# LayerNorm's eps and sign moved from VectorE to ScalarE, four rows of B spread by TensorE, and a new order

**Profiler page.** One profiled execution on the slowest core, in us unless ns is written; L12 is line 12 of the kernel. 1 busy time (PEld: TensorE's weight loads), 2 busy tenths in 40 slices (PEclk: granted clock), 3 DMA queues, 4 the chain that ended last, 5 costly groups with the idle time before them and its releaser, 6 DMA issues. The chain is left out here.

```text
span 497.2 us, 6912 instructions; the slowest of 8 cores (487.8 to 497.2 us)
## 1 busy us (share of the span) xinstructions
PE 427.2 (86%) x1941; PEld 297.3 (60%) x1941; DVE 391.4 (79%) x767; ACT 346.8 (70%) x751; POOL 332.2 (67%) x498
## 2 busy tenths in 40 slices
PE   2699999999999998999998998797778768787755
PEld 2598999978864645667665766363333336354524
DVE  0314451761999999999999999999998999997663
ACT  0124425358889785979799795878768998876465
POOL 0000011412487898999867869998979999988883
PEclk9989999999999999999999999899969989858656
DMA  7995101006960003850003930000445000000001
GB/s 204 208 185 157 58 1 57 1 0 158 274 251 1 1 3 105 174 167 0 2 0 117 314 167 2 1 0 5 144 134 167 0 2 0 15 15 1 21 0 50
DMA packets 18120, 39.30 MB, mean 79 GB/s; under 512 B 3633, under 2 KB 13521, under 8 KB 17986
## 3 DMA queue, kind: packets, MB, share of 16 engines
q1 hardware_dynamic: 16354, 38.65, 27.7%
q10 hardware_dynamic: 1728, 0.21, 0.6%
HBM read 37.45 MB, written 1.40 MB: 78 GB/s over the span
## 5 line engine op out<-in xcount | busy, mean ns | idle before, releaser
L1268 POOL TENSOR_TENSOR ssm_mem<-ssm_mem 128x448 f32<-128x448 f32 (+1 forms) x192 | 177.9, 945 | 26.5 <-ACT ssm_mem L896 14.4
L699 PE MATMUL bank<-ssm_mem,ident 128*128 128x448 f32 (+1 forms) x384 | 166.1, 547 | 29.2 <-POOL ssm_mem L1268 21.6
L1125 DVE TENSOR_TENSOR_SCAN ssm_mem<-bank,ssm_mem 128x452 f32<-128x452 f32 (+1 forms) x192 | 179.8, 964 | 1.7 <-ACT bank L883 0.7
L699 PEld LDWEIGHTS bank<-ssm_mem,ident 128*128 128x128 f32 x384 | 69.4, 202 | 93.6 <-POOL ssm_mem L1268 60.1
L883 ACT ACTIVATE bank<-ssm_mem,amat 128x448 f32<-128x448 f32 (+1 forms) x192 | 108.5, 579 | 12.4 <-DVE ssm_mem L1125 10.1
L1113 DVE TENSOR_TENSOR ssm_mem<-bank,ssm_mem 128x448 f32<-128x448 f32 (+1 forms) x156 | 82.3, 547 | 2.4 <-ACT bank L890 1.3
L1212 POOL TENSOR_TENSOR small<-small,nhalf 112x2 f32<-112x2 f32 (+1 forms) x24 | 17.6, 734 | 65.5 <-DVE small L1053 65.5
L1257 POOL TENSOR_TENSOR ssm_mem<-ssm_mem 128x448 f32<-128x448 f32 (+1 forms) x36 | 36.5, 1014 | 7.9 <-PE bank L699 6.2
L643 PE MATMUL bank<-xT,wfi 96*128 96x224 f32 (+1 forms) x192 | 35.8, 335 | 1.8 <-ACT xT L817 1.4
L672 PE MATMUL bank<-xT,winp 96*128 96x448 f32 (+1 forms) x96 | 36.6, 511 | 0.2 <-DVE xln L1079 0.2
L883 ACT ACT_TABLE_LOAD x28 | 35.9, 1283 | 0.5
(11 more groups left out here) (154 smaller groups left out, 711.0 us busy)
## 6 DMA issues: line engine op xcount, KB each, us to landing
ssm_mem<-rows_scratch SPq DMA_DIRECT2D x16, 896.0 KB, 12.8
ssm_mem<-rows_scratch SPq DMA_DIRECT2D x16, 672.0 KB, 5.4
front_mem<-in_xt SPq DMA_DIRECT2D x6, 672.0 KB, 8.3
out_tiles<-h SPq DMA_DIRECT2D x6, 168.0 KB, 2.1
ssm_mem<-in_q_in SPq DMA_DIRECT2D x1, 768.0 KB, 18.7
front_mem<-in_xt SPq DMA_DIRECT2D x2, 336.0 KB, 14.1
ssm_mem<-in_x0t SPq DMA_DIRECT2D x1, 588.0 KB, 6.4
wtok<-in_w_tok SPq DMA_DIRECT2D x1, 576.0 KB, 7.3
```

The lines of the kernel that those rows point to most:

```text
L699: pe.matmul(images(bank[:, YBANK, :], s), ident[:], carried(st[:, i % STBUF, :], s)[:, :, 1:], start=n == 0, stop=n == N - 1).then_inc(sem ...
L1125: dve.tensor_tensor_scan(st[:, i % STBUF, 0:n], bank[:, i % RATES, 0:n], st[:, i % STBUF, 0:n], 0.0, ALU.mult, ALU.add).then_inc(sems[name ...
L1268: pool.tensor_tensor(part, part, images(bc[:, 1, n, :], s), ALU.mult).then_inc(sems[name], 1)
```

**Timings so far.**

| what | us |
|---|---|
| time, median of 3 runs (lowest, highest) | 497.46 (496.41, 498.51) |
| the profiled execution, its own time | 498.97 |
| its span, first to last instruction, slowest core | 497.2 |
| busy: TensorE, VectorE, ScalarE, GpSimd | 427.2, 391.4, 346.8, 332.2 |
| `minus`, eps, VectorE (small, small_b) | 8.2, 3.6 |
| `minus`, sign, VectorE (small, small_b) | 3.7, 1.2 |

**Computes.**

```python
def _layernorm(x, axis=-1, eps=1e-05):
    m = jnp.mean(x, axis=axis, keepdims=True)
    v = jnp.var(x, axis=axis, keepdims=True)
    return (x - m) / jnp.sqrt(v + eps)
...
# mixer: I = 384 channels, N = 16 states, R = 48
ssm_p = jnp.einsum('bis,ei->bse', h, x_proj_w)
ts, Bm, Cm = jnp.split(ssm_p, [R, R + N], axis=-1)
dt = jax.nn.softplus(jnp.einsum('bsr,ir->bsi', ts, dt_proj_w) + dt_proj_b)
...
dA = jnp.exp(A[None, :, None, :] * dt[:, :, :, None])
dBu = dt[:, :, :, None] * Bm[:, None, :, :] * h[:, :, :, None]
def step(state, xs):
    dA_t, dBu_t, C_t = xs
    state = dA_t * state + dBu_t
    y = jnp.einsum('bin,bn->bi', state, C_t)
    return (state, y)
...
h = _L0_tok_ref(x, L0_tok_W)
h = h + _L0_attn_ref(_layernorm(h, axis=-1), ...)
h = h + _L0_ffn_ref(_layernorm(h, axis=-1), ...)
h = h + _L1_attn_ref(_layernorm(h, axis=-1), ...)
h = h + _L1_ffn_ref(_layernorm(h, axis=-1), ...)
```

**Change tried.**

- `minus` of all four LayerNorms, two small instructions for each pair, goes from VectorE to ScalarE. The eps is now a bias read from a small tensor that GpSimd sets at the start.
- In the first stretch, rows 0 to 3 of B aren't loaded back from HBM. TensorE multiplies with one column of the identity, copied across (`spread`), so that one row stands on all partitions of a bank, and ScalarE copies it to where the load would have put it (`brow0`), four times each. The seven other loads of that stretch stay, and C's first one is now the first.
- The table `AT` is made anew, for all streams.

```diff
 def rows_steps(s):
-    return [("rows", s, k) for k in range(2 * NB)]
+    return [("rows", s, k) for k in range(s == 0, 2 * NB)]
+
+def spread_steps():
+    return [step for n in range(ROWS) for step in (("spread", n), ("brow0", n))]
...
 AT = dict(
...
-    quant=[50, 99, 215, 259, 74, 121, 166, 179, 181, 197, 204, 205, 206, 207, 208, 273],
+    quant=[83, 109, 170, 178, 89, 115, 200, 206, 209, 222, 227, 229, 230, 249, 250, 251],
+    spread=[262, 266, 268, 273, 294, 309, 295, 311],
...
-    mixer0=[238, 240, 246, 252, 239, 244, 247, 253, 241, 245, 248, 254, 255, 256, 297, 263, 275, 417, 426, 420, 430],
+    mixer0=[234, 237, 240, 253, 235, 238, 241, 254, 236, 239, 243, 255, 256, 257, 284, 263, 271, 267, 272, 469, 510],
-    rows0=[299, 300, 323, 364, 377, 391, 421, 436],
+    rows0=[285, 286, 287, 288, 289, 290, 291],
...
         def row_ready(s, which, n):
-            return row_loaded[2 * (n // ROWS) + which], 16 * (s + 1)
+            if s == 0 and which == 0 and n < ROWS:
+                return done("brow0", n)
+            return row_loaded[2 * (n // ROWS) + which], 16 * (s + (which == 1 or n >= ROWS))
+
+        def tables_read():
+
+            return [done("qw", 1, 2), done("m", J - 2), done("arow", J * NR - 1), done("brow", J * NR - 1), done("rate0")]
...
+                elif name == "spread":
+
+                    n, = key
+                    ready(name, n)
+                    pe.wait_ge(*done("ts", 0))
+                    pe.matmul(ps(name, n)[:, 0:width(0)], ident[0:PROWS, BROW + n:BROW + n + 1].to_broadcast([PROWS, 128]), tsT[0:PROWS, 0:width(0)],
+                              start=True, stop=True).then_inc(sems[name], 1)
...
+                elif name in ("minus1", "minus2", "minus3", "minus4"):
+
+                    g, p = key
+                    of, to = (aggr_b, small_b) if name == "minus4" else (aggr, small)
+                    act.wait_ge(*done(f"aggr{name[5]}", g, p))
+                    act.wait_ge(*done("nhalf"))
+                    act.activation(pair(VAR, p, to), of[:, slice(*PAIRS[p]), 1], ACT.Identity, bias=eps[:, 0:1])
+                    act.activation(pair(MINUS, p, to), of[:, slice(*PAIRS[p]), 0], ACT.Copy, scale=-1.0).then_inc(sems[name], 1)
...
+                elif name == "brow0":
+
+                    n, = key
+                    act.wait_ge(*done("spread", n))
+                    if n == 0:
+                        for w in tables_read():
+                            act.wait_ge(*w)
+                    act.activation(bc[:, 0, n, 0:width(0)], ps("spread", n)[:, 0:width(0)], ACT.Copy).then_inc(sems[name], 1)
...
-                elif name in ("minus1", "minus2", "minus3", "minus4"):
-
-                    g, p = key
-                    of, to = (aggr_b, small_b) if name == "minus4" else (aggr, small)
-                    dve.wait_ge(*done(f"aggr{name[5]}", g, p))
-                    dve.tensor_scalar(pair(VAR, p, to), of[:, slice(*PAIRS[p]), 1], LN_EPS, None, ALU.add)
-                    dve.tensor_scalar(pair(MINUS, p, to), of[:, slice(*PAIRS[p]), 0], -1.0, None, ALU.mult).then_inc(sems[name], 1)
```

More of the change, by code:

```diff
@@ L157, in streams @@
 def streams():
-    found = dict(setup=setup_steps(), quant=quant_steps())
+    found = dict(setup=setup_steps(), quant=quant_steps(), spread=spread_steps())
     for g in range(NG):
@@ L199 @@
-    scan11=[827, 828, 820, 819, 840, 844, 856, 861, 829, 838, 846, 854, 872, 878, 839, 864, 848, 867, 873, 884, 863, 865, 858, 868, 885, 887, 870, 866, 849, 874, 886, 888, 871, 869, 852, 875, 889, 890, 879, 880, 877, 896, 906, 915, 883, 881, 894, 898, 919, 920, 900, 901, 895, 903, 925, 934, 904, 902, 907, 909, 926, 935, 910, 905, 913, 916, 936, 957, 917, 911, 914, 922, 939, 958, 929, 923, 918, 938, 941, 965, 930, 931, 921, 944, 951, 970, 945, 946, 940, 950, 953, 986, 947, 948, 943, 966, 971, 987, 988, 1286, 1303],
@@ L200 @@
-    scan12=[952, 962, 973, 961, 969, 977, 996, 1006, 974, 963, 972, 984, 997, 1007, 975, 992, 983, 994, 1016, 1019, 981, 999, 995, 1003, 1024, 1028, 993, 1001, 989, 1004, 1025, 1036, 1000, 1008, 991, 1021, 1039, 1040, 1010, 1009, 1022, 1030, 1042, 1046, 1015, 1012, 1023, 1032, 1044, 1047, 1027, 1026, 1034, 1041, 1060, 1069, 1049, 1050, 1043, 1051, 1068, 1070, 1056, 1052, 1037, 1057, 1078, 1079, 1059, 1058, 1053, 1067, 1081, 1090, 1062, 1065, 1054, 1083, 1089, 1100, 1063, 1066, 1074, 1084, 1091, 1101, 1071, 1073, 1087, 1094, 1102, 1120, 1072, 1095, 1098, 1106, 1110, 1132, 1133, 1291, 1294],
@@ L205 @@
-    scan21=[1234, 1253, 1268, 1258, 1269, 1272, 1293, 1309, 1270, 1259, 1273, 1280, 1295, 1310, 1271, 1265, 1275, 1281, 1302, 1324, 1276, 1290, 1298, 1301, 1314, 1335, 1277, 1289, 1307, 1311, 1332, 1336, 1279, 1308, 1316, 1321, 1333, 1337, 1305, 1315, 1327, 1328, 1348, 1365, 1312, 1319, 1330, 1340, 1353, 1379, 1322, 1331, 1339, 1343, 1360, 1380, 1329, 1347, 1350, 1351, 1362, 1385, 1341, 1345, 1357, 1374, 1387, 1388, 1344, 1349, 1372, 1392, 1400, 1411, 1356, 1368, 1377, 1401, 1404, 1429, 1358, 1395, 1398, 1413, 1416, 1438, 1373, 1383, 1417, 1425, 1435, 1439, 1410, 1396, 1419, 1426, 1437, 1440, 1450, 1466],
@@ L206 @@
-    scan22=[1399, 1414, 1422, 1418, 1424, 1431, 1457, 1461, 1427, 1421, 1433, 1444, 1459, 1463, 1432, 1430, 1436, 1446, 1460, 1464, 1434, 1442, 1448, 1452, 1462, 1465, 1445, 1447, 1451, 1455, 1467, 1483, 1453, 1449, 1469, 1478, 1479, 1485, 1456, 1473, 1475, 1480, 1482, 1486, 1471, 1474, 1488, 1495, 1498, 1505, 1477, 1476, 1489, 1497, 1499, 1512, 1481, 1470, 1491, 1507, 1509, 1520, 1496, 1492, 1502, 1517, 1526, 1540, 1500, 1494, 1503, 1528, 1533, 1541, 1508, 1504, 1527, 1532, 1534, 1550, 1519, 1506, 1535, 1544, 1545, 1552, 1529, 1518, 1539, 1546, 1547, 1579, 1531, 1536, 1548, 1557, 1567, 1582, 1588, 1591],
@@ L211 @@
-    scan31=[1655, 1661, 1664, 1668, 1677, 1682, 1694, 1704, 1667, 1669, 1679, 1684, 1700, 1708, 1690, 1688, 1683, 1693, 1710, 1721, 1696, 1697, 1695, 1698, 1711, 1722, 1703, 1701, 1691, 1714, 1715, 1734, 1705, 1702, 1699, 1717, 1725, 1739, 1706, 1718, 1716, 1719, 1726, 1745, 1730, 1729, 1735, 1737, 1744, 1746, 1733, 1732, 1736, 1738, 1760, 1761, 1741, 1740, 1724, 1743, 1764, 1783, 1749, 1753, 1747, 1756, 1766, 1785, 1750, 1754, 1748, 1757, 1773, 1794, 1752, 1755, 1769, 1777, 1795, 1799, 1759, 1758, 1776, 1778, 1796, 1801, 1771, 1762, 1765, 1779, 1800, 1811, 1784, 1803, 1791, 1816, 1828, 1829, 1833, 1841, 1867],
@@ L212 @@
-    scan32=[1774, 1793, 1786, 1804, 1805, 1820, 1835, 1846, 1802, 1818, 1814, 1827, 1838, 1861, 1822, 1819, 1826, 1840, 1842, 1865, 1823, 1821, 1809, 1852, 1863, 1866, 1824, 1849, 1830, 1856, 1864, 1879, 1851, 1850, 1831, 1868, 1872, 1880, 1853, 1858, 1847, 1869, 1890, 1899, 1877, 1876, 1862, 1886, 1897, 1901, 1878, 1885, 1874, 1893, 1903, 1904, 1882, 1891, 1871, 1907, 1913, 1941, 1883, 1892, 1894, 1908, 1930, 1944, 1889, 1895, 1905, 1918, 1931, 1945, 1900, 1919, 1909, 1929, 1933, 1956, 1915, 1920, 1924, 1937, 1938, 1959, 1921, 1927, 1932, 1948, 1953, 1972, 1955, 1942, 1952, 1961, 1968, 1974, 1980, 1989, 1993],
+    setup=[79, 3, 0, 1, 2, 4, 6, 7, 11, 15, 13, 16, 18, 21, 25, 26, 20, 36, 24, 53, 22, 28, 54, 57, 59, 23, 35, 37, 46, 38, 40, 39, 50, 55, 61, 43, 58, 56, 63, 60, 71, 62, 64, 69, 76, 65, 66, 70, 77, 67, 73, 74, 78, 68, 82, 75, 80, 84, 85, 88, 90, 95, 96, 116, 125, 91, 97, 98, 92, 101, 102, 126, 127, 94, 104, 105, 106, 108, 110, 128, 136, 107, 111, 112, 117, 119, 120, 134, 140, 118, 121, 122, 129, 131, 137, 139, 143, 130, 132, 138, 133, 135, 141, 142, 144, 151, 161, 173, 153, 195, 205],
@@ new lines @@
+    quant=[83, 109, 170, 178, 89, 115, 200, 206, 209, 222, 227, 229, 230, 249, 250, 251],
+    spread=[262, 266, 268, 273, 294, 309, 295, 311],
+    front00=[8, 9, 10, 12, 14, 27, 29, 34, 41, 44, 49, 100, 145, 148, 149, 154, 155, 156, 157, 158, 162, 169, 171, 180, 186, 181, 188, 183, 189, 192, 193, 204, 207, 208, 210, 211, 212, 215, 217],
+    back00=[1263, 1265, 1276, 1282, 1285, 1326, 1333, 1344, 1349, 1353, 1373, 1380, 1389, 1426, 1446, 1459, 1488, 1505, 1525, 1548, 1557, 1583, 1584, 1655, 1667, 1695, 1697, 1700, 1725, 1750, 1726, 1770, 1774, 1786, 1849, 1855, 1878, 1880, 1882, 1883, 2117],
@@ new lines @@
+    front01=[17, 19, 42, 45, 47, 51, 52, 72, 86, 99, 103, 146, 147, 150, 159, 160, 163, 164, 175, 177, 179, 182, 185, 190, 194, 191, 196, 197, 198, 201, 202, 219, 220, 223, 224, 225, 226, 231, 232],
+    back01=[1266, 1277, 1287, 1301, 1317, 1336, 1348, 1364, 1365, 1414, 1417, 1434, 1437, 1473, 1485, 1594, 1610, 1633, 1733, 1757, 1759, 1775, 1803, 1841, 1763, 1801, 1818, 1825, 1845, 1846, 1842, 1865, 1869, 1875, 1885, 1900, 1904, 1905, 1940, 1943, 2118],
+    front02=[48, 81, 93, 113, 114, 123, 124, 167, 184, 199, 213, 216, 228, 244, 246, 247, 248, 252, 259, 261, 264, 269, 274, 318, 327, 333, 337, 334, 347, 382, 384, 385, 394, 397, 404, 411, 417, 440, 473],
@@ new lines @@
```

(51 more changed lines are left out.)

33 lines of the change are left out of this document (removed).

**After the run.** New time over old: 0.9928, so faster.

The kernel took 494.79 us (median of 16 runs) against 497.95 us of the kernel before, timed beside it; the ratio is 0.9928 with a 95% interval of 0.9904 to 0.9951, so by the ratio it is 0.72% or 3.6 us faster. The profiled execution took 496.01 us, its slowest core spans 494.2 us (core 0).

The account below looks back on a forecast made before the run. The prediction took VectorE to bound the kernel while the scans run. It summed 7 (eps) + 1 (sign) - 3 (waits) + 3 (earlier first scan) = 8 us, so 489.5 us, with a range of 481 to 501 us.

Parts of the forecast that it names:

- VectorE bounds the kernel while the scans run: VectorE, busy 98.96 of 100 us between 200 and 300; work taken off shortens that stretch nearly one for one.
- Eps and sign are worth 8 us there: On VectorE's path: removing the eps instruction gains about 7 us, removing the sign instruction perhaps 1 us.
- ScalarE takes the 64 instructions for 13 us, and new waits cost 3 us: ScalarE takes 64 instructions of some 0.2 us; VectorE's waits for its exponentials take 3 us off the gain.
- The prediction's way to the slower side: ScalarE's in-order queue: waits for statistics hold up exponentials, new order loses more; about 503 us, chance of slower 0.20.
- The first scan comes 3 us earlier because B's rows no longer bind: Before the scans: B's first rows spread on chip and C's load first leave softplus, product, exponential; some 3 us gained.
- The order made anew adds uncertainty, not a term: The queues' new order, for all streams, got no size of its own in the sum, only uncertainty.

**Why the prediction was wrong.**

The prediction was 489.5 us, 8 us faster. Measured were 494.79 us, 3.6 us faster (ratio 0.9928, 0.9904 to 0.9951). The direction and the range held, the size is less than half.

**The main cause of the measured outcome.** The new order of the engines' queues starts the first scan some 3.5 us earlier (median of the cores, 123.9 to 120.3 us), and that is all the kernel gained. The 325 us from the first scan to the last did not shorten, because the new order puts the gain multiplication of the last LayerNorm, for the first group, at places where GpSimd makes several products without a pause. There VectorE stood for 4.37 and for 5.46 us at instructions that take some 0.55 and 0.34. From the first scan to the last, that multiplication grew from 3.5 to 13.1 us and VectorE's idle time from 6.0 to 11.0 us. This used up the 9.6 us that eps and sign had taken there, and 4.2 us by which the rounding steps became shorter, which the prediction didn't have. With statistics that read one operand in place of that group's gain, and nothing else changed, the kernel took 486.05 us, 8.7 us less.

**VectorE bounds the kernel while the scans run:** held. When the run without that group's gain made the stretch of the scans 8.9 us shorter, the time fell by 8.7.

**Eps and sign are worth 8 us there:** about right, in the new order alone. They took 9.6 us of VectorE between the first and the last scan. In the new order, putting them back on VectorE and nothing else made the kernel 504.70 us, 10.1 us slower by the ratio, of which the scans' stretch shows 6.4. In the old order their removal gained nothing, as the next step shows.

**ScalarE takes the 64 instructions for 13 us, and new waits cost 3 us:** the instructions took 15.3 us. The waits depend on the order far more than the term allowed. In the old order, the move alone made the kernel 512.27 us, 14.6 us slower than before: between the first and the last scan ScalarE stood still for 6.3 us ahead of eps, and VectorE idled 13 us more. In the new order those waits of ScalarE are 2.7 us, and putting eps and sign back left VectorE's idle time as it was (11.1 against 11.0 us), so the 5 us of added idle time are the order's and not the move's. The prediction's way to the slower side, ScalarE's queue held up by its waits for the statistics, is real in the old order; the new order avoids most of it.

**The first scan comes 3 us earlier because B's rows no longer bind:** the size was right (3.5 us) by luck, as the reason was wrong. In the kernel before, B's first load had landed 1.3 to 4 us ahead of VectorE's first product, so VectorE didn't wait for it. With the four rows loaded from HBM again, the first scan came at 119.0 us, no later; with the move undone it stood at 120.3 us all the same. In the old order it stood at 123.9 us, and at 128.1 with the move alone. So it is the new order that brings it. ScalarE shows a likely reason, which no run tested by itself: the old order has a Gelu on either side of the softplus, the new one none, and so ScalarE loads a function's table seven times ahead of the first scan and not nine. At 1.28 us a load that is by estimate 2.6 of the 3.5 us. The time with the rows loaded, 497.89 us, is by the ratios about 2.8 us above the changed kernel, which the profile doesn't explain.

**"The order made anew adds uncertainty, not a term":** this is the step that failed. The order was put at nothing and was the largest term, in both directions: it starts the scans 3.5 us earlier, it turns the move to ScalarE from a loss into a gain, and it costs 9.5 us at the gain multiplication and 5 us of idle time. With order and spread rows but without the move, the kernel was 1.3% slower than before. The trace of the kernel before could have warned: its eps instructions had a mean of 340 and 456 ns and a median of 170 and 178, with one of 2126 ns. Such a spread in an instruction of fixed size is a wait counted as busy: that one ended 0.03 us after the end of a GpSimd product. Whether an instruction meets GpSimd so is decided by the order, which was being made anew for all of them. The waits didn't pass from eps to the gain multiplication: with eps gone in the old order it took 3.9 us between the first and the last scan, and with eps back in the new order 11.1.

The Trainium skill, "SBUF — State Buffer", section "Who interferes with whom", states the rule behind these rows: GpSimd shares a pair of ports with VectorE, and a VectorE instruction with two SBUF inputs blocks against a GpSimd instruction that reads SBUF, as does one in a mode that uses both ports, while one with at most one SBUF input outside these modes doesn't. The traces agree: the gain multiplication (two SBUF inputs) took 0.34 to 5.46 us, and the statistics in its place (one input) a mean of 339 ns at the same place in the order. For the modes that use both ports, that page of the Trainium skill has whichever instruction issues first hold the pair "for the whole instruction". Here VectorE was not served between GpSimd instructions that followed each other without a gap, five of which began after the multiplication, so the price was the rest of the run, not of one instruction.

**What to carry to other kernels.**

An instruction of fixed size whose mean stood well above its median was here waiting while counted as busy; find what such a wait is for before crediting the busy time to a move, and look where a new order puts every other instruction that can wait for the same thing. An order of the queues isn't noise around a change: undo it and the change one at a time, since here the move alone made the kernel slower (ratio 1.0293), the order with the spread rows alone did too (1.0131), and together they made it faster (0.9928). A small instruction moved to another engine brings its wait along, and in a queue that runs in order everything behind it waits too.

**What the runs showed of the hardware that was not expected.**

- A VectorE multiplication with both inputs in SBUF can wait through several GpSimd instructions: 5.46 us through the rest of one and five whole ones, ending 0.2 us after the last. GpSimd had run out of work by then and idled for 2.9 us. On all eight cores the longest of the eight gain multiplications took 5.42 to 5.46 us.
- It doesn't always wait for a pause of GpSimd. Another gain multiplication of the same kernel, 2.21 us long, was served between two GpSimd instructions that followed each other without a gap, on all eight cores; the second of them, a small one, took 0.51 us there against a median of 0.20. What decides between the two cases isn't shown.
- Statistics and reductions of VectorE with one SBUF input ran unhindered in the same stretch (339 and about 480 ns), and so did products with one operand in PSUM (0.48 to 0.65 us over 156).
- With the gain multiplication's waits gone, the rounding steps took 2.5 us more between the first and the last scan: part of such a wait can move on.
